# Source products between sorting rounds, a first norm on ScalarE, and one-hots from 16-bit operands

## The edit

The first norm moves to ACT, ahead of the permutation (sums of rows, squares of the centred rows, a square root; DVE does only the reciprocal and one product), and the input is transposed there too. Of the ten source half products PE makes five ahead of the permutation and one ahead of each of rounds 5, 10, 15, 20 and 25; ACT copies them out and DVE adds their bias later, from SBUF. After the permutation only the ten destination half products are left, and the 23 octets of counts stand two or three behind each. The one-hots over lanes, and those of the counts, are laid out with the four columns innermost, from operands of 16 bits, so PE reads them with a stride of four elements. Of a round's four `to_item`, DVE makes two, ACT one and POOL one. Declarations of tiles and semaphores are left out below; the 16-bit copies lie in `lin_row`, which is free then.

```diff
-FOUR, BUFS, NORM_AT = 4, 4, 12
+FOUR, BUFS = 4, 4
 APART = ((0, 112), (112, P))
+BESIDE, EVERY = 5, 5
...
-            lane_one = sb("lane_one", [P, 2, FOUR, EB], F16, order)
-            to_lane = sb("to_lane", [P, BUFS, FOUR, 2, EB], F16, order)
+            lane_one = sb("lane_one", [P, 2, EB, FOUR], F16, order)
+            to_lane = sb("to_lane", [P, BUFS, 2, EB, FOUR], F16, order)
...
-                return range(m * OCTETS // (4 * T), (m + 1) * OCTETS // (4 * T))
+                return range(m * OCTETS // (2 * T), (m + 1) * OCTETS // (2 * T))
+            def early_bank(m):
+                return bank[(2, 3, 6, 7)[m % 4]]
...
+                pool.wait_ge(total_ok, 1)
+                nc.gpsimd.iota(iota_n, pattern=[[1, P], [0, FOUR]], base=1, channel_multiplier=0,
+                               allow_small_or_imprecise_dtypes=True).then_inc(iota_ok, 1)
...
                 pool.wait_ge(place_ok, 1)
                 for i in range(COLS // FOUR):
                     if i >= BUFS:
                         pool.wait_ge(permuted, i - BUFS + 1)
-                    for u in range(2):
-                        c = i * FOUR + u
-                        nc.gpsimd.tensor_scalar(to_item[:, i % BUFS, u, :], slot_item[0:P, 0:NQI], item_f[:, c:c + 1], None,
-                                                ALU.is_equal).then_inc(item_hot, 1)
+                    nc.gpsimd.tensor_scalar(to_item[:, i % BUFS, 0, :], slot_item[0:P, 0:NQI],
+                                            item_f[:, i * FOUR:i * FOUR + 1], None, ALU.is_equal).then_inc(item_hot, 1)
...
+                for n in range(2 * T):
+                    t, h = divmod(n, 2)
+                    pe.wait_ge(xn_ok, t + 1)
+                    if n >= 2:
+                        pe.wait_ge(xT_ok, n - 1)
+                    for u in range(3):
+                        c = 3 * h + u
+                        last = nc.tensor.transpose(bank[6 + n % 2][:, u * P:(u + 1) * P],
+                                                   x_rows[:, t, c * 128:(c + 1) * 128], ident[0:P, 0:P])
+                    last.then_inc(turned, 1)
...
+                def source_product(m):
+                    t, h = divmod(m, 2)
+                    pe.wait_ge(xT_ok, 2 * T)
+                    pe.wait_ge(w_in[0], 16)
+                    if m >= 4:
+                        pe.wait_ge(early_copied, m - 3)
+                    for kk in range(KD):
+                        last = nc.tensor.matmul(early_bank(m)[0:P, 0:HALF], xT[:, kk, t * P:(t + 1) * P],
+                                                weights[:, 0, kk, h * HALF:(h + 1) * HALF],
+                                                start=(kk == 0), stop=(kk == KD - 1))
+                    last.then_inc(early_ok, 1)
+                for m in range(BESIDE):
+                    source_product(m)
                 for i in range(COLS // FOUR):
+                    if i and i % EVERY == 0 and BESIDE - 1 + i // EVERY < 2 * T:
+                        source_product(BESIDE - 1 + i // EVERY)
                     pe.wait_ge(lane_hot, i + 1)
-                    for u in range(FOUR):
-                        if u < 2:
-                            pe.wait_ge(item_hot, 2 * i + u + 1)
-                        else:
-                            pe.wait_ge(item_hot_act, 2 * i + u - 1)
+                    for u in (2, 3, 1, 0):
+                        if u == 0:
+                            pe.wait_ge(item_hot, i + 1)
+                        elif u == 1:
+                            pe.wait_ge(item_hot_act, i + 1)
                         for e in range(2):
-                            last = nc.tensor.matmul(bank[e][:, 0:NQI], to_lane[:, i % BUFS, u, e, :],
-                                                    to_item[:, i % BUFS, u, :], start=(i == 0 and u == 0),
-                                                    stop=(i == COLS // FOUR - 1 and u == FOUR - 1))
+                            last = nc.tensor.matmul(bank[e][:, 0:NQI], to_lane[:, i % BUFS, e, :, u],
+                                                    to_item[:, i % BUFS, u, :], start=(i == 0 and u == 2),
+                                                    stop=(i == COLS // FOUR - 1 and u == 0))
                     last.then_inc(permuted, 1)
                 pe.wait_ge(col_ok, 2)
+                pe.wait_ge(early_copied, 2 * T)
                 for b in range(2):
...
             def order_act(act):
+                act.wait_ge(x_in, 32)
+                for t in range(T):
+                    nc.scalar.activation(fs[0:P, t, :], x_rows[:, t, :], ACT.Copy,
+                                         accum_out=x_sum[:, t:t + 1]).then_inc(x_summed, 1)
+                act.wait_ge(x_summed, T)
+                nc.scalar.activation(x_mean[:], x_sum[:], ACT.Copy, scale=-1.0 / D).then_inc(x_centre, 1)
+                act.wait_ge(x_centre, 1)
+                for t in range(T):
+                    nc.scalar.activation(fs[0:P, t, :], x_rows[:, t, :], ACT.Square, bias=x_mean[:, t:t + 1],
+                                         accum_out=x_square[:, t:t + 1]).then_inc(x_squared, 1)
+                act.wait_ge(x_squared, T)
+                act.wait_ge(eps_ok, 1)
+                nc.scalar.activation(std[:], x_square[:], ACT.Sqrt, scale=1.0 / D, bias=eps[0:P, :]).then_inc(std_ok, 1)
+                act.wait_ge(norm_ok, 1)
+                for t in range(T):
+                    nc.scalar.activation(x_rows[:, t, :], x_rows[:, t, :], ACT.Identity, scale=rstd[:, t:t + 1],
+                                         bias=x_shift[:, t:t + 1]).then_inc(xn_ok, 1)
+                for n in range(2 * T):
+                    act.wait_ge(turned, n + 1)
+                    t, h = divmod(n, 2)
+                    nc.scalar.copy(xT[:, 3 * h:3 * h + 3, t * P:(t + 1) * P],
+                                   bank[6 + n % 2][:, 0:3 * P].rearrange("p (k n) -> p k n", k=3)).then_inc(xT_ok, 1)
...
+                def copy_source(m):
+                    t, h = divmod(m, 2)
+                    act.wait_ge(early_ok, m + 1)
+                    nc.scalar.copy(fs[0:P, t, h * HALF:(h + 1) * HALF], early_bank(m)[0:P, 0:HALF]).then_inc(early_copied, 1)
+                for m in range(BESIDE - 1):
+                    copy_source(m)
                 act.wait_ge(slotted, 2)
                 act.wait_ge(place_ok, 1)
                 link = Chain(act, act_chain)
                 for i in range(COLS // FOUR):
                     if i >= BUFS:
                         act.wait_ge(permuted, i - BUFS + 1)
-                    for u in range(2):
-                        c = i * FOUR + 2 + u
-                        link(nc.scalar.activation(away_item[:, u, :], slot_item[0:P, 0:NQI], ACT.Abs,
-                                                  bias=minus_item[:, c:c + 1]))
-                        nc.scalar.activation(to_item[:, i % BUFS, 2 + u, :], away_item[:, u, :], ACT.Relu,
-                                             scale=-1.0, bias=1.0).then_inc(item_hot_act, 1)
-                    if i == NORM_AT:
-                        act.wait_ge(var_ok, 1)
-                        nc.scalar.activation(std[:], mv[:, :, 1], ACT.Sqrt, bias=eps[0:P, :]).then_inc(std_ok, 1)
+                    c = i * FOUR + 1
+                    link(nc.scalar.activation(away_item[:, i % 2, :], slot_item[0:P, 0:NQI], ACT.Abs,
+                                              bias=minus_item[:, c:c + 1]))
+                    nc.scalar.activation(to_item[:, i % BUFS, 1, :], away_item[:, i % 2, :], ACT.Relu,
+                                         scale=-1.0, bias=1.0).then_inc(item_hot_act, 1)
+                    if i % EVERY == 1 and BESIDE - 1 + i // EVERY < 2 * T:
+                        copy_source(BESIDE - 1 + i // EVERY)
                 act.wait_ge(permuted, COLS // FOUR)
                 for e in range(2):
                     nc.scalar.copy(col[:, e, 0:NQI], bank[e][:, 0:NQI]).then_inc(col_ok, 1)
+                for e in range(2):
+                    nc.scalar.copy(col16[:, e, :], bank[e][:, 0:NQI]).then_inc(col_ok, 1)
                 act.wait_ge(row_turned, 1)
...
+                link(nc.vector.tensor_copy(local16[:], local1[:]))
...
                 nc.vector.tensor_tensor(total[:], ends_g[:, 1:], ends_g[:, 0:GROUPS], ALU.subtract).then_inc(total_ok, 1)
+                dve.wait_ge(std_ok, 1)
+                link(nc.vector.reciprocal(rstd[:], std[:]))
+                nc.vector.tensor_tensor(x_shift[:], x_mean[:], rstd[:], ALU.mult).then_inc(norm_ok, 1)
...
-                nc.vector.scalar_tensor_tensor(out=lane_f[:], in0=item_f[:], scalar=-float(EB), in1=place[:],
+                nc.vector.scalar_tensor_tensor(out=lane16[:], in0=item_f[:], scalar=-float(EB), in1=place[:],
                                                op0=ALU.mult, op1=ALU.add).then_inc(place_ok, 1)
...
+                dve.wait_ge(slotted, 2)
...
```

(119 more changed lines are left out.)

## The computation

```python
def _layernorm(x, axis=-1, eps=1e-05):
    m = jnp.mean(x, axis=axis, keepdims=True)
    v = jnp.var(x, axis=axis, keepdims=True)
    return (x - m) / jnp.sqrt(v + eps)

def gatv2(x, src, dst, Ws, bs, Wd, bd, attn):
    H, D = attn.shape
    fs = (x @ Ws + bs).reshape(-1, H, D)
    fd = (x @ Wd + bd).reshape(-1, H, D)
    e = jax.nn.leaky_relu(fs[src] + fd[dst], 0.2)
    logits = jnp.einsum('ehd,hd->eh', e, attn)
    ...                      # softmax over the edges of each dst, weighted sum of fs[src]

x = x + _L0_gnn_ref(_layernorm(x, axis=-1), src, dst, ...)   # two gatv2 layers
x = x + _L0_ffn_ref(_layernorm(x, axis=-1)[None], ...)[0]    # 16 experts, 1 shared, top 3
```

## Baseline

| what | us |
|---|---|
| three runs | 2136.61, 2132.2, 2139.09; median 2136.61 |
| profiled execution, its own time | 2140.43 |
| its span in the trace | 2138.8 |
| first and last permutation matmul start | 53.5 and 167.0 |
| first half product of layer 0 starts | 175.86 |
| last octet of counts, start and length | 282.68, 1.63 |
| first matmul of the attention stage starts | 293.10 |

### One profiled run, no edit

The page is one execution under the profiler, slowest core; times in us unless marked ns, Lnnn a source line. Parts: engine busy times, 40 slices in busy tenths (PEclk is TensorE's granted clock), DMA queues, the critical chain, the costliest instruction groups (busy, mean ns, idle before and its releaser), DMA issues. The chain is left out here.

```text
span 2138.8 us, 35523 instructions
## 1 busy us (share of the span) xinstructions
PE 1798.7 (84%) x8050; PEld 1311.5 (61%) x8051; DVE 1352.2 (63%) x1791; ACT 833.0 (39%) x1837; POOL 857.2 (40%) x887
## 2 busy tenths in 40 slices
PE   0458979999947588999994579999999999999998
PEld 0335557777737555777773366776777666667665
DVE  7986768888869633555553676465635666556652
ACT  0551046777645302333331132244423344344431
POOL 3791015666612100565662136333343333334332
PEclk9999989999968699999997769999999999999999
DMA  9400012111153120211112070366732688747853
GB/s 301 127 1 4 1 48 72 42 42 42 42 141 95 46 80 25 47 40 40 39 40 70 0 260 10 98 219 201 241 112 74 222 296 294 240 148 239 294 196 101
DMA packets 104999, 247.49 MB, mean 116 GB/s; under 512 B 37471, under 2 KB 38229, under 8 KB 104196
## 3 DMA queue, kind: packets, MB, share of 16 engines
q1 hardware_dynamic: 64850, 200.10, 28.4%
q10 hardware_dynamic: 18720, 28.09, 4.9%
q0 software_dynamic: 21376, 18.62, 4.5%
HBM read 219.62 MB, written 30.43 MB: 117 GB/s over the span
## 5 line engine op out<-in xcount | busy, mean ns | idle before, releaser
L1524 PE MATMUL psum<-w,work 128*128 128x384 f32 x1344 | 447.7, 491 | 13.2 <-ACT work L1627 13.2
L769 POOL DMA_INDIRECT logit_tab<-logit,idx x352 | 339.3, 964 | 245.0 <-issue 116.3
L1524 PEld LDWEIGHTS psum<-w,work 128*128 128x128 f32 x1344 | 255.0, 192 | 185.0 <-issue 21.0
L803 PE MATMUL psum<-fs_hi,pick 125*128 x704 | 250.3, 356 | 56.7 <-ACT pick L848 28.4
L1198 DVE TENSOR_TENSOR w_lo<-w_in_rows,w_hi 128x1536 fp32r<-128x1536 f32 x96 | 194.6, 2055 | 105.2 <-ACT w_hi L1195 102.9
L803 PE MATMUL psum<-fd_hi,pick 125*128 x704 | 255.7, 363 | 0.0
L899 DVE SCALAR_TENSOR_TENSOR relu<-psum,attn_s 128x768 f32<-128x768 f32 x176 | 161.6, 955 | 139.7 <-PE psum L803 122.5
L1383 POOL PARTITION_BROADCAST all_rows<-row x112 | 201.7, 1801 | 96.5 <-DMA row<-in_L_ffn_ln_b 57.0
L803 PE MATMUL psum<-fd_lo,pick 125*128 x704 | 239.5, 340 | 0.0
L803 PE MATMUL psum<-fs_lo,pick 125*128 x704 | 239.4, 340 | 0.0
L1195 ACT CAST w_hi<-w_in_rows 128x1536 fp32r<-128x1536 f32 x96 | 138.7, 1481 | 172.6 <-DMA w_in_rows<-in_L_ffn_fc_w 154.5
(11 more groups left out here) (318 smaller groups left out, 2764.8 us busy)
## 6 DMA issues: line engine op xcount, KB each, us to landing
w_in_rows<-in_L_ffn_fc_w SPq DMA_DIRECT2D x96, 768.0 KB, 6.0
w<-in_L_ffn_fc_w SPq DMA_DIRECT2D x96, 768.0 KB, 5.1
rows<-row_tab ACTq DMA_DIRECT2D x92, 256.0 KB
logit_tab<-absent SPq DMA_DIRECT2D x5, 2187.5 KB
pair<-logit_tab SPq DMA_DIRECT2D x5, 2187.5 KB
logit_tab<-logit,idx POOLq DMA_INDIRECT x352
weights<-in_L_gnn_W1s SPq DMA_DIRECT2D x1, 2304.0 KB
weights<-in_L_gnn_W1d SPq DMA_DIRECT2D x1, 2304.0 KB
```

The costliest lines, as they stand in the source:

```text
L769: nc.gpsimd.indirect_dma_start(logit_tab[k], bass.IndirectOffsetOnAxis(ap=idx[:, u:u + 1], axis=0), logit[:, u, :], None).then_inc(scatter ...
L803: last = nc.tensor.matmul(psum[0:EB, to + lo:to + hi], pick[:, i, v, side * EB:(side + 1) * EB], parts[side][half][:, bass.ds(tiles[2 * (i ...
L1524: last = nc.tensor.matmul(bank[3 + b][:, 0:HALF], hT[:, c, :], w2[:, c, b * HALF:(b + 1) * HALF], start=(c == 0), stop=(c == KF - 1))
```

## Expected

DVE, then POOL, bound the permutation and PE the half products; PE would become the permutation's limit. Savings of 18 + 4 + 11 = 33 us, less about 1 at the start, gave 2136.6 - 32 = 2105 us, 2090 to 2122 in 8 of 10 cases.

## Timing with the edit

Change in run time: -2.4%.

The kernel takes 2083.36 us (median of 5 runs, 2078.5 to 2097.78) against 2136.55 us: the ratio is 0.9757, with a 95% interval of 0.9727 to 0.9788. It is 53 us faster, where 32 us were forecast and 14.6 to 46.6 us were the forecast's range. The profiled execution took 2097.78 us (span 2096.2 us).

A forecast was written before the change was run, and what follows sets the result against it.

The forecast's parts named there:

- PE becomes the limit: Permutation: PE bounds 37 rounds of 1.5 to 1.6 us plus five products of 4.1 us, about 78 us; 18 us saved.
- reads of weights with a stride: Permutation, strongest way to a slower kernel: each `to_lane` weight load 0.4 us longer adds 118 us, about 2220 us; slower 0.05.
- DVE set them up to 96 us: Permutation before the change: DVE sets the pace up to 96 us, POOL after that at 2.5 us a round.
- DVE's round of about 1.5 us: Permutation: with 16-bit operands DVE's round falls to an estimated 1.5 us in place of about 2.
- The start was to lose 1 to 2 us: Ahead of the permutation: norm, transposes and five products fit under DVE's ranking and packing, at most 1 or 2 us lost.
- The transposes behind the permutation: Behind the permutation: the ten transposes go, saving 4 us.
- Half products: Projection stage: ten half products leave, 108 us becomes 97 us; 11 us saved, not 48, as second octets cost 3.7 us.

## Review

### Why the forecast of 2105 us was wrong, though the direction was right

The main cause of the 53 us is that the rounds of the permutation got shorter, on the engines that set their pace. DVE's one-hots over lanes take 736 ns from 16-bit operands in place of 1294 ns, and the norm has left its rounds. POOL makes one one-hot a round in place of two. The 37 rounds behind DVE's packing of words took 58.2 us in place of 94.2 us, though five of the source half products now run on PE between them. With the one-hots over lanes made from 32-bit operands alone, these rounds took 87.5 us and the kernel 2122.3 us, 39 us more than with the whole change: the 16-bit operands are the largest part.

That the products cost next to nothing in the permutation is shown as well. With all ten put in a block behind it the 37 rounds still took 58.3 us, and the kernel 2120.8 us, 37 us more than with the whole change. These 37 us are the price of a block of products with nothing beside it, and not what the move earned: before the change the products stood between the octets of counts, and taking them out of that stage gave 13.0 us.

- **The step that failed: "PE becomes the limit", with 1.5 us for a round of PE.** The forecast took PE's round from its row before (61.3 us over 40 rounds) and added the products: 37 rounds of 1.5 to 1.6 us and five products of 4.1 us, 78 us. Measured were 58 us, 77.5 to 135.8. Five rounds of PE and a product would have been 5 x 1.5 + 4.1 = 11.6 us; they took 7.56 us, because a round of PE takes 0.70 us behind a product. DVE stayed the limit, as the rounds took no less without any product between them. The row before had shown PE at 1.2 GHz, by its pace: from 75 us on every burst of 8 took 1.46 us, with 0.42 to 2.15 us of standing before it. After the change most bursts run at 2.4 GHz.

  This is shown three times. With twelve idle matmuls added to each round of the kernel before, the burst of 8 fell from 1.46 to 0.83 us. With the products put in a block behind the permutation it fell from 1.44 to 0.85 us, where the granted clock went from 0.50 to 0.98 around four rounds without a gap. With one-hots from 32-bit operands it was back at 1.47 us once the last product had passed and PE stood 0.67 to 1.64 us before each burst. The Trainium skill, "TensorE: Matmul & The Clock Gate", section "What's actually happening", says that the gate is set by how busy PE has been recently, and that the throttled state is the default. The bursts behind work and behind long standing agree with it. The length of the gaps alone does not decide it, though: bursts of 0.85 us followed gaps of 0.40 to 1.05 us with the products in a block, and bursts of 1.46 us gaps of 0.42 us before the change.
- **It was not the layout.** The forecast feared reads of weights with a stride. With the new layout alone in the kernel before, the burst stayed at 1.47 us; at full clock, a matmul took 0.083 us with a stride (in a stream without gaps) and the same without.
- **PE's clock alone earned nothing.** The kernel before with PE kept busy took 0.998 of its time (0.996 to 1.001), since DVE and POOL set the rounds. (The forecast had DVE set them up to 96 us; PE in fact waited for DVE's `to_lane` until 122 us and for POOL from there.) PE's short round counts once the products run between rounds: with six more matmuls in each round of the changed kernel, five rounds and a product took 9.67 us, and the kernel 2094.5 us, 11 us more.
- **DVE's round of about 1.5 us was right.** It is 1.42 us at the permutation's end (bursts start at 132.07 and 133.49 us) to about 1.7 us while POOL works beside it, and 58.2 / 37 = 1.57 us in the mean. The Trainium skill, "VectorE: DVE Perf Modes", section "What auto-detection actually checks", asks for every tensor to be of 16 bits with step 1 for the doubled rate of a two-source operation. The trace agrees in kind: `to_lane` went from 1294 to 736 ns, which is 0.57 and not a half, and with one 32-bit operand it is back at 1225 ns.
- **The start was to lose 1 to 2 us and lost 6.4.** The input reaches ACT at 23.07 us, the norm's root ends at 33.9 us, and DVE waits 9.13 us for it ahead of the ranking's second half; before, it waited 3.46 us there for PE. The forecast set no time at which the input lands. A kernel that moves this wait was not run; the figure rests on the trace.
- **The transposes behind the permutation: 4 us forecast, 5.0 measured.**
- **Half products: 11 us forecast, 13.0 measured (108.5 to 95.5 us), near in size by luck and wrong in mechanism.** An octet is eight matmuls whose target columns PE reads from memory. The forecast gave a second octet in a row 3.7 us because no product hid its 2.54 us of issue. With an octet moved to the middle of each half product nothing was gained (2083.8 us): octets come about every 4.1 us whether half a product lies between them or none, which is best read as the time that PE's sequencer needs to issue one. Before, a product and its octet kept PE's array busy for 4.85 us, longer than the 4.1 us of issue, 20 times. After, 23 octets need 23 x 4.1 = 94 us of issue by this reading, and the ten products are hidden beneath it. Taking away 41 us of work gave 13 us because issue was just behind.

The sum of the parts is 49.4 us at the start of attention: 31.6 + 5.0 + 13.0, less 0.1 us in the wait between. The 17 us more than the 32 forecast are 20 us of the permutation's rounds, 1 us of the transposes and 2 us of the stage behind, less 5 us more for the late start.

What stays open: what POOL's halved share and the norm's move earned by themselves. Of the 36 us by which the 37 rounds got shorter, 29 came back with 32-bit operands, and about 7 are left for these two. How much the 16-bit operands would earn with POOL's old share was not run. Open too is how the 4.1 us of an octet divide into the reading of the columns and the matmuls.

### What to carry to other kernels

- A matmul's duration on an engine that waits half the time may be that of the low clock. Before it goes into a sum for a denser schedule, compare it with one from a stretch where PE works through.
- Work put into the gaps of an engine that waits for another can be nearly free. Here five source products between the rounds, 20 us of PE's time, and five ahead of them moved the permutation's end by 1.1 us.
- A run that puts work back in another form does not price the old form. The products as a block cost 37 us; between the octets, where they had stood, they cost 13 us.
- Where matmuls take their address from memory, look whether PE's time of issue is a limit of its own: octets of eight came every 4.1 us whatever stood between them, and removing 41 us of products gave 13 us.

### What the runs showed of the hardware that was not expected

- The granted clock in the profile before reads 1.00 through the permutation, while its bursts take the 1.46 us that other runs show at 0.50. Keeping PE busy brought them to 0.83 us, so that reading of 1.00 was not the clock there; the pace of known matmuls was the better witness.
- DVE writing 16-bit values with a stride of four elements took 2536 ns (median) for 125x1024, against 1294 ns (mean) for the same operation with the output packed; one operand was of 32 bits in both.
- PE reading 128 columns of 16-bit weights with a stride of four elements took 113 ns in the kernel after, against 98 ns packed in the kernel before with PE kept busy, both at full clock. The spacing of the matmuls in a stream without gaps was 0.083 us in both cases.
- With both operands read at that stride, the counts' burst of eight behind a product took 1.08 us in place of 0.62. It cost nothing that shows here, as the octets came no faster than every 4.1 us anyway.
